# A sandwich of attention and two local-attention layers on eight cores: the token shift before the feed-forward by DMA in place of a matmul

**Profiler page.** The page is one execution under the profiler, slowest core; times in us unless marked ns, Lnnn a source line. Parts: engine busy times, 40 slices in busy tenths (PEclk is TensorE's granted clock), DMA queues, the critical chain, the costliest instruction groups (busy, mean ns, idle before and its releaser), DMA issues. The chain is left out here.

```text
span 635.5 us, 16043 instructions; the slowest of 8 cores (624.9 to 635.5 us)
## 1 busy us (share of the span) xinstructions
PE 566.2 (89%) x6590; PEld 357.6 (56%) x6590; DVE 460.2 (72%) x910; ACT 387.2 (61%) x857; POOL 185.8 (29%) x252
## 2 busy tenths in 40 slices
PE   1989797999999999999996665999999999999885
PEld 1535344566654565656535234766766767756674
DVE  4658697799998999999703999477477477567725
ACT  2662366788887888888892246266565556655630
POOL 3685022333223333210000440270180180081101
PEclk9999899899999999999997696899999999999989
DMA  6697257223334433320006000000000000000000
GB/s 169 193 137 166 44 56 91 62 78 92 94 73 73 89 86 88 90 57 3 3 2 162 3 2 0 1 2 0 2 1 1 1 1 2 1 0 2 1 10 34
DMA packets 25993, 31.31 MB, mean 49 GB/s; under 512 B 7268, under 2 KB 22468, under 8 KB 25920
## 3 DMA queue, kind: packets, MB, share of 16 engines
q1 hardware_dynamic: 20848, 21.28, 14.6%
q0 software_dynamic: 4352, 8.93, 7.9%
q10 hardware_dynamic: 720, 0.07, 0.1%
HBM read 24.76 MB, written 4.92 MB: 47 GB/s over the span
## 5 line engine op out<-in xcount | busy, mean ns | idle before, releaser
L624 DVE TENSOR_REDUCE max_part<-ps_ring 128x2 f32<-128x1024 f32 x192 | 227.5, 1221 | 26.8 <-PE ps_ring L846 25.9
L761 ACT ACTIVATE x_in<-ps_s 128x487 f32<-128x487 f32 (+1 forms) x192 | 98.8, 579 | 34.5 <-PE ps_s L897 34.1
L761 ACT ACTIVATE pe_in<-ps_s 128x487 f32<-128x487 f32 (+1 forms) x192 | 101.8, 579 | 18.8 <-PE ps_s L897 14.7
L897 PE MATMUL ps_s<-part 98*32 98x487 bf16 (+3 forms) x1024 | 74.5, 323 | 5.7 <-issue 3.0
L897 PE MATMUL ps_s<-q_stack,k_stack 98*32 98x243 bf16 (+3 forms) x1024 | 75.6, 320 | 2.6 <-issue 1.4
L846 PE MATMUL ps_ring<-part 96*32 96x512 bf16 (+1 forms) x736 | 70.7, 382 | 0.3
L846 PE MATMUL ps_ring<-k_stack,q_stack 96*32 96x512 bf16 (+1 forms) x736 | 68.1, 380 | 2.9 <-DMA k_stack<-k_scratch 1.9
L913 PE MATMUL ps_o<-x_in,v_pad 128*32 128x365 f32 x512 | 60.8, 471 | 0.0
L1736 ACT ACTIVATE lscores<-lscores,s_bias,s_scale 128x256 f32<-128x256 f32 x80 | 46.8, 586 | 19.0 <-DVE s_bias L1925 19.0
L913 PE MATMUL ps_o<-pe_in,v_pad 128*32 128x365 f32 x512 | 57.7, 475 | 0.4 <-ACT pe_in L761 0.4
L897 PEld LDWEIGHTS ps_s<-part 98*32 98x32 bf16 x1024 | 35.9, 96 | 35.1 <-issue 9.7
(11 more groups left out here) (216 smaller groups left out, 1050.3 us busy)
## 6 DMA issues: line engine op xcount, KB each, us to landing
k_scratch<-part SPq DMA_DIRECT2D x12, 256.0 KB, 6.7
wqkv_sb<-in_L_ffn_wqkv POOLq DMA_DIRECT2D x24, 128.0 KB, 2.7
w_sb<-in_L_ffn_w POOLq DMA_DIRECT2D x16, 170.5 KB, 2.6
part<-k_scratch SPq DMA_DIRECT2D x8, 192.0 KB, 3.6
k_stack<-k_scratch SPq DMA_DIRECT2D x7, 192.0 KB, 3.8
w_sb<-in_L_ffn_w POOLq DMA_DIRECT2D x10, 128.0 KB, 2.4
pe_in<-in_const_pe SPq DMA_DIRECT2D x2, 512.0 KB, 11.2
wqkv_sb<-in_x SPq DMA_DIRECT2D x2, 512.0 KB, 9.0
```

The source lines that it names most:

```text
L624: nc.vector.reduce_max(to, use_bank(i)[0:rows, :, :], AX_X).then_inc(ring_left, 1)
L761: nc.scalar.activation(probs[at % P_BUFS][:, lo:hi], s_bank(i)[:, 0:hi - lo], ACT.Exp, scale=DH1 ** -0.5).then_inc(s_left, 1)
L897: mm = nc.tensor.matmul(s_bank(i)[at, to:to + b - a], k_stack[u][0:STACK, k + at.start:k + at.stop], q_stack[u][0:STACK, a:b], start=True, ...
```

**Old kernel.**

| what | value |
|---|---|
| time, median of 3 runs | 634.66 us (629.72 to 636.96) |
| the profiled execution | 637.33 us, span of its slowest core 635.5 us |
| granted TensorE clock, mean of each core | 0.961 to 0.974 |
| busy share of the span: PE, DVE, ACT, POOL | 89%, 72%, 61%, 29% |
| layers stage on the chain: `plu` L1574 (up projection) | 16.9% |
| shift matmuls, whole span | 20 at L1542 (median 275 ns) and 16 at L1545 (median 321 ns) |
| from the turn of the next hidden tiles (L1440) to the first q, k, v matmul (L1458) on the chain, passes 1 to 4 | 1.42, 1.90, 1.49, 1.91 us |

**Computes.**

```python
def shift_token(t):
    t1, t2 = jnp.split(t, 2, axis=-1)
    t2 = jnp.pad(t2, ((0, 0), (1, 0), (0, 0)))[:, :-1]
    return jnp.concatenate([t1, t2], axis=-1)

def _layer(x, wqkv, qs, ksc, wo, lg, lb, w1, b1, w2, b2):
    h = shift_token(x)
    q, k, v = jnp.split(h @ wqkv, 3, axis=-1)
    ...                      # l2norm, rotary, windows of 128 keys and the 128 before
    x = x + o @ wo
    h = shift_token(x)
    mu = h.mean(-1, keepdims=True)
    var = h.var(-1, keepdims=True)
    h = (h - mu) / jnp.sqrt(var + 1e-05) * lg + lb
    a, g = jnp.split(h @ w1 + b1, 2, axis=-1)
    return x + (a * jax.nn.gelu(g, approximate=False)) @ w2 + b2

x = x + _layernorm(attention_block(_layernorm(x)))
x = x + _layernorm(layer_1(layer_0(_layernorm(x))))
```

**Modification.** The shifted half of eight of the ten tiles (all but the last pair) is made by two DMAs on SyncE's queue: one row from the tile before (or from a row of zeros), and 127 rows of the tile itself, each row going one partition further. The half now lies in SBUF (`moved`, two buffers) and not in the PSUM bank `pld`. VectorE waits for the DMA of its own tile, where it waited for the shift matmuls of both tiles of the pair. TensorE's calls of `shift_mid` in passes 1 to 4 are gone; those of the last pair stay.

```diff
+        moved = sbs("moved", [P, P])
+        zero_row = sb("zero_row", [1, P])
...
-        def shift_bank(t):
+        def by_dma(t):
+
+            return t in full and t < FIRST_OF_LAST
+
+        def has_before(t):
+            return follows(t) and t - 1 in full
+
+        def shifted_half(t):
+            if by_dma(t):
+                return moved[t % 2][:]
             return bank_y[1 - t % 2][:, 0:P] if t == LAST else bank_down[:, t % 2 * P:(t % 2 + 1) * P]
...
-        shift_ps, stat_step = signals("shift_ps"), signals("stat_step", 3)
+        shift_ps, stat_step = signals("shift_ps", tasks=(FIRST_OF_LAST, LAST)), signals("stat_step", 3)
+        half_moved = signals("half_moved", 2 * 16, tasks=[t for t in full if by_dma(t)])
...
+            def move_half(t):
+                b = t % 2
+                hn_ready[b].wait_before(sp, t)
+                if has_before(t):
+                    mid_ready[1 - b].wait(sp, t - 1)
+                    sp.dma_start(moved[b][0:1, :], x_mid[(t - 1) % X_BUFS][P - 1:P, P:D]).then_inc(half_moved[b].sem, 16)
+                else:
+                    sp.wait_ge(once, N_ONCE)
+                    sp.dma_start(moved[b][0:1, :], zero_row[:]).then_inc(half_moved[b].sem, 16)
+                mid_ready[b].wait(sp, t)
+                sp.dma_start(moved[b][1:P, :], x_mid[t % X_BUFS][0:P - 1, P:D]).then_inc(half_moved[b].sem, 16)
+
+            for t in full:
+                if by_dma(t):
+                    move_half(t)
             for n, t in enumerate(last_layer):
...
                 for t in tasks:
                     turn_x(t)
-                for t in feed:
-                    shift_mid(t, p)
                 for t in tasks[:1]:
                     make_qkv(t)
...
             def moments(t):
                 b = t % 2
-                shifted = shift_bank(t)
+                shifted = shifted_half(t)
                 mid_ready[b].wait(dve, t)
                 nc.vector.bn_stats(stats[b][:, 0], x_mid[t % X_BUFS][:, 0:P]).then_inc(stat_step[b].sem, 1)
-                for u in sharers(t):
-                    shift_ps[u % 2].wait(dve, u)
+                if by_dma(t):
+                    half_moved[b].wait(dve, t)
+                else:
+                    shift_ps[b].wait(dve, t)
                 nc.vector.bn_stats(stats[b][:, 1], shifted).then_inc(stat_step[b].sem, 1)
...
                 if t - X_BUFS in full:
                     bias_added[b].wait(dve, t - X_BUFS)
                     hn_ready[b].wait(dve, t - X_BUFS)
-                    u = t - X_BUFS + 1
-                    shift_ps[u % 2].wait(dve, u)
+                    for u in (t - X_BUFS, t - X_BUFS + 1):
+                        if by_dma(u):
+                            half_moved[u % 2].wait(dve, u)
+                        else:
+                            shift_ps[u % 2].wait(dve, u)
```

More of the change, by code:

```diff
@@ L1295, in layers @@
         table_asked = sem("table_asked")
-        N_CONST, N_ONCE = 16 * 4, 2
+        N_CONST, N_ONCE = 16 * 4, 3
         block = ctx.enter_context(nc.Block())
@@ L1341, in _ @@
             nc.gpsimd.memset(zero_col[:], 0.0).then_inc(once, 1)
+            nc.gpsimd.memset(zero_row[:], 0.0).then_inc(once, 1)
             pool.wait_ge(once, N_ONCE)
@@ L1539, in shift_mid @@
                 ten.wait_ge(mix_step[MIXES - 1], 1)
-                to = shift_bank(t)
-                before = follows(t) and t - 1 in full
+                to = shifted_half(t)
+                before = has_before(t)
                 mm = nc.tensor.matmul(to, shift[:, 0], x_mid[t % X_BUFS][:, P:D], start=True, stop=not before)
@@ L1846, in centre @@
                 rstd_ready[b].wait(dve, t)
-                for n, src in enumerate((x_mid[t % X_BUFS][:, 0:P], shift_bank(t))):
+                for n, src in enumerate((x_mid[t % X_BUFS][:, 0:P], shifted_half(t))):
                     nc.vector.tensor_scalar(hn[b][:, n * P:(n + 1) * P], src, mv[b][:, 0:1], rstd[b][:],
```

**Estimate beforehand.** The prediction took the chain of waits through TensorE at the start of four passes as the bound: (1.42 + 1.90 + 1.49 + 1.91) - 4 x 0.73 = 3.8 us less, transfers hidden, giving 631.0 us, range 626.5 to 636.5.

**Effect.** The edit cost 4.1% of the run time.

The kernel with the change takes 662.9 us against 635.8 us (medians of four executions each): ratio 1.041, 95% interval 1.034 to 1.047, slower by about 26 us. In some executions of most of these kernels the cores of one die show a lower granted clock and the time is longer (730.2 us in one of the four): the medians are of all executions, the ratios only of the undisturbed ones. The profiled execution has a span of 658.3 us on its slowest core (647.5 to 658.3), with a mean granted clock of 0.941 to 0.954, lower than before on every core.

A forecast was written before the change was run, and what follows sets the result against it.

The forecast's parts named there:

- TensorE's work at the start of a pass falls away and saves 3.8 us: Start of passes 1 to 4: without shift matmuls TensorE begins q, k, v sooner, 3.8 us less in sum.
- A transfer of half a 128 KB store takes 2.0 us with its start: Moving a tile's half between partitions: estimated at 2.0 us, from a 128 KB store's 1.7 us from issue to landing.
- The slack before TensorE waits is 1.4 us, so over 3.4 us of transfer puts it on the chain: Before TensorE turns hn in pass 2: hn complete at about 462.7, asked for at about 464.1, some 1.4 us spare.
- The other side: the last half comes some 6 us after its x_mid, and the kernel ends near 641 us: Late transfers stall turning hn 2.6 us in each of four passes, 10.4 less 3.8 saved; slower by over 1% chance 0.09.

**Why the prediction was wrong.**

The prediction was 631.0 us (626.5 to 636.5); the kernel took 662.9 us. The main cause of the measured outcome is that the transfer of 127 rows isn't spread: it moves at 22 GB/s with a DMA share of 0.07, about one engine of sixteen, so that the second tile's half lands 6.2 us after its `x_mid` in place of the 2.0 us that the prediction used, and TensorE has to wait for the centred half. The number that shows it: the same single transfer with 126 rows (which leaves out the last one) lands in 2.3 us, and that kernel takes 629.8 us. From the first `x_mid` of a pair to that of the next, summed over the four changed passes, it takes 187.2 us, where the changed kernel takes 213.7 and the kernel before 190.7.

Point by point:

- *TensorE's work at the start of a pass falls away and saves 3.8 us.* Right. With neither shift nor transfer the four passes took 187.1 us against 190.7, 3.6 us less; with 126 rows by one transfer 187.2. The q, k, v matmuls began right behind ScalarE's copy of the turned tile, as was said.
- *A transfer of half a 128 KB store takes 2.0 us with its start.* This step failed. It took the time by bytes from the store of a whole tile (1.7 us, 128 rows), and 128 rows became 127. The measured times are 4.9 us for the first tile of a pass and 6.2 us for the second, which stands behind the first. While they move, the DMA share is 0.07, about a sixteenth. The number of rows decides: 112 rows and 15 rows in two transfers took 2.6 us from the first issue and the kernel 632.3 us; 113 and 14 rows, cut one row later, again moved at a share of 0.08, landed 5.7 us after `x_mid`, and the four passes took 214.2 us. 113 and 127 are primes; 112, 15 and 126 can be split evenly over 16, 15 and 14 engines. By the Trainium skill's "DMA: Bandwidth & Descriptors", section "Why a DMA increments its semaphore by 16 and not by 1", a transfer uses the largest number of engines up to 16 that divides its outermost dimension, and 127 partitions use one. The times of all four kernels with transfers agree with that; the trace gives the share of all engines and not which one worked. The pieces of 14 and 15 rows are too small to show by their times whether they were spread, and no run had a large odd number of rows with a divisor, so the runs alone do not tell "prime" from "odd".
- *The slack before TensorE waits is 1.4 us, so over 3.4 us of transfer puts it on the chain.* The slack was read well: 6.2 us is 2.8 us past it, and when GpSimd's `turned` (its product for the rotary step) was held back until the centring was done, TensorE waited 1.87 + 0.36 = 2.2 us in pass 2, with 0.44 us of work between.
- *The other side: the last half comes some 6 us after its x_mid, and the kernel ends near 641 us.* The way was named with about the right landing (6.2 us), but given a small chance and priced some 20 us too low. Two costs hang on the wait that its sum left out. First, the centring of the second tile now falls beside GpSimd's `turned`: its two instructions took 1.27 and 1.29 us, and 0.35 and 0.34 us when GpSimd was made to wait for them; TensorE's wait in pass 2 rose from 2.2 to 4.1 us by it. Second, the granted clock: after a stretch in which TensorE was busy for 0.44 of 3.90 us, the next 7.3 us had a granted clock of 0.77, and twelve matmuls took 6.85 in place of 5.15 us. With GpSimd held back the four passes took 201.3 us, 12.4 less than in the changed kernel and 10.6 more than before, and the kernel took 644.8 us (ratio 1.013); the clock then stayed at 1.00 in two of the four passes and fell in the other two. So the late half by itself, with what it still took from the clock, cost some 8 to 11 us, where that way had 6.6.

The sum against a kernel without transfer, over four passes: 213.7 - 187.1 = 26.6 us. TensorE's waits for `hn` are 16.5 us of it. The second q, k, v matmuls of the four passes took 6.85, 6.85, 7.43 and 7.18 us against 5.15 each, 7.7 us more by the clock. Nearly all of the last 2.4 us is the turning of the centred halves: without a wait its four instructions take 0.44 us on the chain, and now two take 0.44 us, then the wait comes, and the other two take 0.44 us again (0.69 in passes 3 and 4, at the lower clock), 2.3 us more. Against the kernel before, 3.6 us of saving come off, which leaves the 23.0 us measured.

That `turned` is what holds the centring up is shown: with `turned` behind it the centring takes a quarter of the time. That the two engines share something when both work in SBUF is shown only by the lengths: their instructions end together (the first centring at 472.98 us and, by half of its pair's length, the first half of `turned` near 472.9), and `turned` itself takes 2.46 us beside the centring and 2.48 behind it. The Trainium skill's "SBUF — State Buffer", section "Who interferes with whom", tells of a port pair that the two take as an exclusive lock, which a `tensor_scalar` can take when it runs in a two-port mode; the 1.27 us against 0.35 us agree with it.

**What to carry to other kernels.**

Count the rows of a DMA before pricing it by its bytes: in this kernel 127 rows took 4.9 to 6.2 us, and 126 rows, or 112 and 15, took 2.3 to 2.6. A shift by one partition of a tile of 128 rows leaves 127; a cut into 112 and 15 cured it here, and a cut into 113 and 14 did not. And price a new wait with what it pushes together and with the clock: in pass 2 here, 2.2 us of wait became 4.1 us once two engines met, and the granted clock then took 1.7 us more.

**What was not expected of the hardware.**

- One row more or fewer in a transfer of 64 KB changed the time from issue to landing from 2.3 us (126 rows) to 4.9 us (127 rows), and the four passes by 26.5 us.
- The granted clock fell to 0.77 of a 7.3 us stretch behind two idle spans of TensorE of 1.87 and 2.24 us with 0.44 us of work between them. Behind 1.87 and 0.36 us it stayed at 1.00, but in another pass of the same run it fell behind 1.89 and 0.36 us, so nearly the same idle spans went either way.
- SyncE's issue of the 126-row transfer itself took longer (0.79 to 0.84 us) than that of 127 rows (0.60 to 0.68 us), though the data came so much sooner.
